# The first attention group of a decoder layer: part of its work placed ahead of the last rotary rotation

**Trace summary.** The page is one execution under the profiler, slowest core; times in us unless marked ns, Lnnn a source line. Parts: engine busy times, 40 slices in busy tenths (PEclk is TensorE's granted clock), DMA queues, the critical chain, the costliest instruction groups (busy, mean ns, idle before and its releaser), DMA issues.

```text
span 3121.8 us, 60862 instructions
## 1 busy us (share of the span) xinstructions
PE 2765.5 (89%) x18158; PEld 2012.1 (64%) x18158; DVE 1685.8 (54%) x3066; ACT 1109.2 (36%) x2141; POOL 1304.4 (42%) x962
## 2 busy tenths in 40 slices
PE   6998999988799899997988999999798899999978
PEld 5875555684777555576577755558658775555854
DVE  4465777251646577724164667762426466775242
ACT  2213555315111455522421244552242124555133
POOL 4233555515232355542523344564142324556324
PEclk9998999999899899998999989999899998999989
DMA  4242211246523222125643411211563431211267
GB/s 143 81 127 73 52 40 40 69 118 227 198 96 119 60 53 52 27 69 163 228 151 120 127 39 42 52 40 66 170 236 126 133 114 41 53 41 39 68 189 253
DMA packets 194114, 322.64 MB, mean 103 GB/s; under 512 B 19088, under 2 KB 103056, under 8 KB 193360
## 3 DMA queue, kind: packets, MB, share of 16 engines
q1 hardware_dynamic: 172560, 245.49, 26.4%
q0 software_dynamic: 21312, 74.20, 7.1%
HBM read 209.51 MB, written 110.10 MB: 102 GB/s over the span
## 4 chain that ended last, share of the span: by engine, by line
PE 67%; DVE 12%; issue 10%; DMA 5%; POOL 2%; ACT 2%; DVEq 1%; SPq 1%; ACTq 0%; POOLq 0%
PE ps L1253 11%; PE ps L1110 10%; PE ps L1185 9%; PE ps L1129 8%; PE ps L1168 8%; PE ps L1290 4%; PE ps L1300 4%; PE ps L1194 4%; PE ps L1094 3%; DVE mx L911 2%; PE ps L1063 2%; PE ps L1134 2%; DVE work L897 1%; DVE attn L941 1%; PE ps L1042 1%
## 5 line engine op out<-in xcount | busy, mean ns | idle before, releaser
L911 DVE TENSOR_REDUCE mx<-ps 128x1 f32<-128x512 f32 (+3 forms) x1216 | 741.3, 652 | 348.6 <-PE ps L1134 221.4
L698 ACT ACTIVATE work<-ps 128x512 f32<-128x512 f32 (+3 forms) x1536 | 660.7, 493 | 658.9 <-PE ps L1168 553.8
L1129 PE MATMUL ps<-kst,ring 96*128 96x512 f32 (+3 forms) x1536 | 509.3, 382 | 65.2 <-DVE mx L911 33.4
L1168 PE MATMUL ps<-ring,kst 98*128 98x512 f32 (+3 forms) x1536 | 512.4, 390 | 40.3 <-ACT work L698 25.0
L1110 PE MATMUL ps<-x_hi,ring 128*128 128x512 f32 x1280 | 409.9, 402 | 22.4 <-POOL attn L505 22.4
L1168 PEld LDWEIGHTS ps<-ring,kst 98*128 98x128 f32 x1536 | 277.4, 196 | 201.7 <-ACT work L698 99.3
L1129 PEld LDWEIGHTS ps<-kst,ring 96*128 96x128 f32 x1536 | 281.7, 197 | 172.4 <-DVE mx L911 73.6
L522 POOL TENSOR_SCALAR_AFFINE_SELECT work<-work 128x512 f32<-128x512 f32 x256 | 185.0, 723 | 481.4 <-ACT work L698 481.1
L1253 PE MATMUL ps<-ring,x_hi 128*128 128x256 f32 x2048 | 374.3, 284 | 0.0
L464 POOL TENSOR_TENSOR ring<-raw,ring 128x1024 fp32r<-128x1024 f32 x80 | 190.1, 2385 | 436.3 <-ACT ring L624 436.2
L1185 PE MATMUL ps<-work,vg 128*32 128x512 f32 (+3 forms) x3072 | 315.3, 531 | 43.1 <-DVE attn L941 40.1
(11 more groups left out here) (109 smaller groups left out, 3573.9 us busy)
## 6 DMA issues: line engine op xcount, KB each, us to landing
raw<-chunks_dram SPq DMA_DIRECT2D x118, 512.0 KB, 3.8
ring<-qk_dram SPq DMA_DIRECT2D x192, 256.0 KB, 4.2
qk_dram<-r_hi SPq DMA_DIRECT2D x80, 256.0 KB, 2.0
qk_dram<-attn SPq DMA_DIRECT2D x80, 256.0 KB, 2.5
y_dram<-x_hi SPq DMA_DIRECT2D x32, 512.0 KB, 3.3
y_dram<-x_lo SPq DMA_DIRECT2D x32, 512.0 KB, 4.7
x_hi<-z_dram SPq DMA_DIRECT2D x16, 1024.0 KB, 9.1
out_dram<-h SPq DMA_DIRECT2D x32, 512.0 KB, 6.5
```

The lines of the kernel that those rows point to most:

```text
L698: act.activation(work[:, n % 3, j, 0:w], ps[:, S_BANKS[(GQ * n + j) % 3], 0:w], ACT.Exp, scale=SCALE).then_inc(e_set, 1)
L911: v.tensor_reduce(out=mx[:, 1 - u, j:j + heads, qt, kh], in_=bank[:, 0:heads * w].rearrange("p (j n) -> p j n", j=heads), axis=AX_X, op=AL ...
L1129: last = mm_(bank[:, w * j:w * j + w], ring[0:96, 4 * (1 - u) + j0 + j, P * qt:P * qt + P], kst[0:96, 1 - u, H * kh:H * kh + w], start=Tru ...
L1168: mm_(ps[:, S_BANKS[(GQ * n + j) % 3], 0:w], kst[0:98, u, P * kt:P * kt + P], ring[0:98, 4 * u + j, q0:q0 + w], start=True, stop=True).the ...
```

**Starting point.**

- median of 3 runs: 3133.28 us (3126.25 to 3136.57)
- the profiled execution, its own time: 3123.67 us
- its span in the profile: 3121.8 us
- TensorE matmul busy: 2765.5 us, 89% of the span
- VectorE busy: 1685.8 us, 54%
- ScalarE busy: 1109.2 us, 36%
- GpSimd busy: 1304.4 us, 42%
- mean granted TensorE clock: 0.944
- chain that ended last, TensorE's share: 67%

**Reference program.**

```python
def _L0_attn_ref(hidden_states, Wq, Wk, Wv, Wo):
    q = (hidden_states @ Wq.T).reshape(bsz, q_len, NH, HD).transpose(0, 2, 1, 3)
    k = (hidden_states @ Wk.T).reshape(bsz, q_len, NKV, HD).transpose(0, 2, 1, 3)
    v = (hidden_states @ Wv.T).reshape(bsz, q_len, NKV, HD).transpose(0, 2, 1, 3)
    q = _apply_rope(q, cos, sin)
    k = _apply_rope(k, cos, sin)
    k = jnp.repeat(k, GROUPS, axis=1)
    v = jnp.repeat(v, GROUPS, axis=1)
    logits = jnp.einsum('bhqd,bhkd->bhqk', q, k) * scale
    logits = jnp.where(causal[None, None], logits, jnp.finfo(logits.dtype).min)
    attn = jax.nn.softmax(logits, axis=-1)
    out = jnp.einsum('bhqk,bhkd->bhqd', attn, v)
    out = out.transpose(0, 2, 1, 3).reshape(bsz, q_len, NH * HD)
    return out @ Wo.T

h = _L0_tok_ref(...)
h = h + _L0_attn_ref(_layernorm(h, axis=-1), ...)
h = h + _L0_ffn_ref(_layernorm(h, axis=-1), ...)
```

**Patch.** In the first group of each turn: the second of the maxima transposes (T1) is read by VectorE within the last rotation, between the product with the cosines and the swap. TensorE waits ahead of the first scores for the readings of all projected halves but the last two, ahead of the third score for all but the last, and ahead of the first weighted values for the last. ScalarE's high part of the last rotation follows the exponentials of step 0. SyncE sends T1's maxima rows after the first half of the load of group 1, then stores the last tile, then loads the second half. The pieces M begin in step 2 (before: step 3), and D stands in step 10 behind three pieces (before: behind one).

```diff
 ORDER = {
-    "first": ["S S S T1 S W", "S S S S W", "S S S S W", "M S M S M S M S W", "M S M S M S M S W N0", "M S M S M S M S M W",
-              "T0 M S M S M S M S W", "M S M S M S M S W", "M S M S M S M S M W", "M S M S M S M S W", "M S D M S M S M S W", "M S M S M S M S W"],
+    "first": ["S S S T1 S W", "S S S S W", "M S M S M S M S W", "M S M S M S M S W", "M S M S M S M S W N0", "M S M S M S M S W",
+            "T0 M S M S M S M S W", "M S M S M S M S W", "M S M S M S M S W", "M S M S M S M S W", "M S M S M S D S W", "M S M S M S S W"],
...
                 gate(p_ps, (b + 1) * (2 * MT))
-                for x in range(2):
-                    load_group(b, 1, 1, x)
+                load_group(b, 1, 1, 0)
+                max_rows(b, 0, 0, 1, "first")
                 store(MT - 1)
+                load_group(b, 1, 1, 1)
...
                     gi = b * NKV + g
-                    max_rows(b, g, u, 1, kind)
+                    if kind != "first":
+                        max_rows(b, g, u, 1, kind)
...
-                for u in range(2):
-                    rotated_hi(MT - 2 + u, 0)
-                    rotated_hi(MT - 2 + u, 1)
+                rotated_hi(MT - 2, 0)
+                rotated_hi(MT - 2, 1)
+                rotated_hi(MT - 1, 0)
...
                         w = step_range(n)[1]
+                        if first and n == 1:
+                            rotated_hi(MT - 1, 1)
                         if first and n == 2:
                             gate(p_lo, (b + 1) * (2 * MT) + 2)
...
                         if fill:
-                            maximum("start", -1, 1, fill.pop(0))
+                            maximum(*fill.pop(0))
...
-                    rotate(4 + n // 2, n // 2 % 2, n % 2, START[n + 1] if n < 11 else ())
+                    rotate(4 + n // 2, n // 2 % 2, n % 2,
+                           [("start", -1, 1, k) for k in START[n + 1]] if n < 11 else [("first", 0, 0, 0)])
...
                             if token in ("M", "T0", "T1"):
-                                maximum(kind, g, u, k)
+                                if kind != "first" or k > 0:
+                                    maximum(kind, g, u, k)
                                 k += 1
...
-                pe.wait_ge(p_cos, (b + 1) * (2 * MT))
+                pe.wait_ge(p_cos, (b + 1) * (2 * MT) - 2)
...
+                    if first and n == 0 and j == 2:
+                        pe.wait_ge(p_cos, (b + 1) * (2 * MT) - 1)
                     pe.wait_ge(e_set, gi * NEXP + GQ * n + j + 1)
...
+                    if first and n == 0:
+                        pe.wait_ge(p_cos, (b + 1) * (2 * MT))
                     if n == 0:
                         pe.wait_ge(vg_set, gi + 1)
```

More of the change, by code:

```diff
@@ L1153, in _, with scores @@
                     projection(m, u, hf, START[n])
-                pe.wait_ge(p_cos, (b + 1) * (2 * MT))
+                pe.wait_ge(p_cos, (b + 1) * (2 * MT) - 2)
                 gate(k_ones, b + 1)
-                def scores(g, u, n, own, j):
+                def scores(g, u, n, own, j, first):
                     gi = b * NKV + g
@@ L1169, in scores, with weighted @@
                         start=True, stop=True).then_inc(st_ps, 1)
-                def weighted(g, u, n):
+                def weighted(g, u, n, first):
                     gi = b * NKV + g
@@ L1210, in gathered @@
                         if m >= 0:
-                            weighted(g, u, m)
+                            weighted(g, u, m, first)
                         elif not first:
-                            weighted(g - 1, 1 - u, NSTEP + m)
+                            weighted(g - 1, 1 - u, NSTEP + m, False)
                     for m in WEIGHTED[n]:
@@ L1229, in group @@
                             if token == "S":
-                                scores(g, u, n, own, j)
+                                scores(g, u, n, own, j, kind == "first")
                                 j += 1
```

**Predicted.** TensorE was taken as the limit, outside a seam of about 16 us in each of four turns. 3.6 - 0.6 + 1.5 + 0.3 = 4.8 us a turn, 19 us in all, gave 3114 us, between 3099 and 3130.

**Effect.** The kernel now needs 0.8% less time.

The changed kernel takes 3105.47 us (median of 5 runs, 3098.43 to 3119.01) beside 3133.28 us before: a ratio of 0.992, 95% interval 0.9894 to 0.9945, or 27.8 us less by the medians. It is faster, and by more than the 19 us forecast. The profiled execution took 3100.59 us, its span is 3098.7 us, with TensorE busy for 2762.8 us, VectorE 1688.6, ScalarE 1108.3 and GpSimd 1301.9: nearly the same busy times as before. The rows that answer to the earlier trace rows are in the timelines of the changed kernel, first turn (start us, us, engine, line, work, idle before and what ended it); the last projection ends at 243.3 us.

A forecast was written before the change was run, and what follows sets the result against it.

The forecast's parts named there:

- the clock's term: TensorE at a clock of 0.53 from 249 to 259 us, after its gaps; 0.3 us a turn for shorter gaps.
- the early start: Seam between last projection and first group: three scores start at once, table load and step 0's exponentials run meanwhile; 3.6 us.
- a stretched rotation: Two small copies of transposed maxima stretch VectorE's last rotation, delaying exponentials of steps 1 and 2; 0.6 us back.
- the table of the order: Pieces from step 2, accumulator's addition two pieces later: part of the 2.97 us stall near the group's end goes; 1.5 us.
- The first gap: Before the first scores, which wait until VectorE has read the last projected half; 2.28 us removed.
- the table load: 1.28 us load ahead of step 0's exponentials, to run while VectorE finishes the rotation; about 1.3 us off the second gap.
- the strongest danger: Maxima rows delay store and load, step 2's pieces wait for a load; 3 us net loss a turn, 3145 us; slower 0.06.
- The three terms for idle time: Per turn: 3.6 us for the start, less 0.6 for the rotation, plus 1.5 for the group's order.

**Why the direction and the range were right, and the clock's term too small.**

The forecast was 3114 us, 4.8 us less in each of four turns, as 3.6 for the early start, less 0.6 for a stretched rotation, plus 1.5 for the table of the order and 0.3 for the clock. Measured were 3105.5 us (ratio 0.992, interval 0.9894 to 0.9945), 27.8 us less.

**The main cause.** The time was saved inside the first attention group of each turn: it became 7.4 us shorter on average (58.9 to 51.5 us, from the end of the last projection to the first score of the second group), which is 29.4 us in four turns; the rest of the profiled span grew by 6.3 us. Of the 7.4 us, 3.8 are idle time of TensorE (10.3 to 6.5 us a turn), and the other 3.6 us are the same work done with 9.4 us less at half clock. Two things bring it, each shown by a kernel that had only this. With only the table of the order changed (the maximum pieces, TensorE's raw scores of the next group that VectorE reduces, begin in step 2, and D, VectorE's last addition of exponentials, stands later) the kernel took 3107.3 us and the group 5.9 us less. With only the early start (scores and exponentials ahead of the last rotation's high part, and the new order of transfers) it took 3114.0 us and the group 4.3 us less. They overlap, so that together they give 7.4 and not 10.2 us. That the table is the larger source is shown by the traces of one execution each, in all four turns; the kernels' times are too close to rank the two.

**The start, forecast 3.0 us net.** Right in size, and near it in its parts. With the early start alone, step 3 began 2.9 us earlier. The first gap of 2.28 us went whole. Of the second the forecast took 1.3 us off for the table load and put 0.6 back for the rotation, which the two small copies stretch: 0.7 us net. The rotation did get 0.6 us longer (2.77 to 3.38 us). The table load of 1.28 us did leave the path, but ScalarE then waited 1.75 us for that rotation, on which the high part and then the exponentials of step 1 hang, and the gap fell from 2.71 to 2.31 us, 0.4 and not 0.7. The Trainium skill gives such a load about 1283 ns (ScalarE: Activation LUTs, What ACT_TABLE_LOAD costs). It puts the load right before the ACTIVATE that needs it (the Trainium skill, ScalarE: Activation LUTs, Step-by-step: what each stage is for). The trace agrees with the duration, and in the changed kernel it shows the load issued right behind ScalarE's last copy, over 0.92 us ahead of the first exponential. The Trainium skill adds to the load, in the section on its cost, a drain of about 1380 ns (ScalarE: Activation LUTs, What ACT_TABLE_LOAD costs). Here no such time stands in the rows: in the kernel before the first exponential follows the end of the load by 0.02 us.

**The start within the whole change.** That lead is not seen in the changed kernel at step 3, which begins 1.0 us later than before and 3.9 us later than with the early start alone. The forecast named a wait of step 2's pieces for a load that has not landed as the strongest danger. It is there, 1.24 us in the first turn. With these four pieces moved behind that step's scores and weighted values the wait was gone and step 3 began 1.5 us earlier, but the group was only 0.7 us shorter. The danger was real and small; most of the later start of step 3 is the pieces' own time, which is work brought forward and not lost.

**The table of the order, forecast 1.5 us.** The forecast meant a part of TensorE's 2.97 us stall near the group's end, and that stall became one of 1.42 us: 1.55 us less, as forecast. But the table does more. With it alone TensorE's idle time fell by 2.9 us a turn, and on top of the early start by 1.2 us; with the work that then ran at the higher clock it shortened the group by 5.9 us alone and by 3.1 us on top of the early start (54.6 to 51.5 us). From the first score of step 5 to that of step 7 the kernels took 13.6 us a turn before, 13.3 with the early start alone and 10.6 with the table, alone or not; from step 9 to the group's end they took 15.5, 15.5 and, with the table, 12.0 alone and 11.8. The place of D is worth 1.9 us a turn in this last stretch, both when it was moved back in the changed kernel and when it was moved alone in the kernel before, though that kernel's time (ratio 0.9996, 0.9968 to 1.0023) does not show it. The rest are the pieces. VectorE, idle for 12.8 us before, starts on them sooner, and step 5 has one less. They give about 4 us with the old start and 1.2 us on top of the early start, both by difference; which of the two matters, the earlier pieces or the thinner steps, was not shown. From step 5 to step 7 of the first turn TensorE's idle time fell from 2.2 to 1.3 us and its busy time from 11.4 to 9.4 us.

**The clock, forecast 0.3 us.** This is the term that was mis-sized, about twelvefold. The three terms for idle time sum to 4.5 us, and 3.8 were measured; the clock gave 3.6 us. The forecast looked for it where the clock was low before, from 249 to 259 us, and there it stayed low (0.53 and 0.51). It came back where stalls went: the granted clock rose from 0.75 to 0.84 between steps 5 and 7, and from 0.56 to 0.83 behind step 11, where TensorE fell to its lower level behind the 2.97 us stall for VectorE, 5.5 us ahead of the group's end, and now falls behind a stall of 1.42 us, 1.9 us ahead of it. In the first turn the time at half clock in the group fell from 22.6 to 15.6 us. By the rule of the Trainium skill that the penalty is about this time multiplied by one minus the share of the clock (TensorE: Matmul & The Clock Gate, Terms), that is about 3.5 us by its estimate; the trace has 3.0 us less busy time for the same instructions.

**The maxima rows sent ahead of the loads.** Without this part the kernel took 3099.2 us and no scores waited for the rows. It is not a cause of the gain.

**What stays open.** The group alone saved 29.4 us in the profiled pair and the span 23.1 us. In the other groups and the rest of the turn TensorE spent 24 us more at half clock than before (252.7 and 276.9 us), of which at most half is lost time. The time at half clock in the groups behind the first varied between 56 and 100 us over the eight profiled kernels, though nothing there had been edited; the kernel with the shortest first group (50.8 us) has 100 us of it and took 3109.8 us. The 6.3 us that the rest of the span took back brought the total nearer to the 19 us forecast; that part of the agreement is luck, as the forecast did not consider it. Whether a change in the first group makes such falls likelier later was not settled.

**What to carry to other kernels.**

A shorter gap at the head of a stage is worth what is left of it at the stage's end, and another order of two engines' work within the stage can be worth more than the gap: here 5.9 us against 4.3 us a turn. When a stall is taken away, count the clock behind it too; of the 7.4 us gained, about half was the same matmuls at a higher granted clock. And if a release frees an engine, look for what its next instruction waits for: here 1.28 us of table load left the path and 0.4 us came out of the gap, as the next copy waited for a rotation that had itself become 0.6 us longer.

**What the runs showed of the hardware.**

The falls of TensorE's clock move with the stalls, and here they cost as much: in the first group 10.3 us of idle time went with 25.2 us at half clock a turn before, 6.5 with 15.8 in the changed kernel, and 5.1 with 14.3 where step 2's pieces stand behind its scores. Falls in later, unedited groups differ from kernel to kernel by up to 44 us of half-clock time in a profiled launch (56 to 100 us); the two kernels whose first group differs by 0.7 us a turn can't be told apart by their medians (3105.5 and 3109.8 us).
